# Fetching the packed rows and adjacency of a graph step three steps ahead instead of two

### What is the reference?

```python
def _graph_conv(x, adj, W, b):
    A = adj + jnp.eye(n)
    deg = jnp.sum(A, axis=-1)
    dinv = jnp.where(deg == 0, 0.0, deg_safe ** (-0.5))
    norm_adj = dinv[:, :, None] * A * dinv[:, None, :]
    support = jnp.einsum('bnd,de->bne', x, W)
    return relu(jnp.einsum('bnm,bme->bne', norm_adj, support) + b)
...
for g, idx in enumerate(GROUPS):
    h = _graph_conv(x_g, adj_g, W1[g], b1[g])
    out_g = _graph_conv(h, adj_g, W2[g], b2[g])
    fused = fused.at[:, idx, :].add(norm_w[g] * out_g)
...
x = x + graph(layernorm(x), adj, ...)
# experts: top 2 of 8 by softmax(x @ Wr + br); each is gelu(layernorm(x) W1 + b1) W2 + b2
x = x + experts(layernorm(x), ...)
```

### What was edited?

`load_pack(j)` fetches the packed rows and adjacency of step j. Its two waits, its buffers and its transfers are as before. Ahead of the loop it is now called for step 2 as well, and inside the loop for step i+3 instead of i+2. The call in the loop stands, as before, ahead of SyncE's wait for the result of step i. So the fetch of step 3 now comes ahead of the wait for result 0, and each further one moves ahead of one more such wait.

```diff
             sp.wait_ge(nt_out, 16 * 5)
-            done = 0
+            load_pack(2)
             for i, (g, q) in enumerate(QUADS):
                 p = ROWS[g]
-                if i + 2 < NQ:
-                    load_pack(i + 2)
+                if i + 3 < NQ:
+                    load_pack(i + 3)
```

### What does the profiler show before the change?

The page is one execution under the profiler, slowest core; times in us unless marked ns, Lnnn a source line. Parts: engine busy times, 40 slices in busy tenths (PEclk is TensorE's granted clock), DMA queues, the critical chain, the costliest instruction groups (busy, mean ns, idle before and its releaser), DMA issues.

```text
span 815.5 us, 27716 instructions
## 1 busy us (share of the span) xinstructions
PE 662.0 (81%) x9224; PEld 612.0 (75%) x9224; DVE 548.3 (67%) x1592; ACT 512.9 (63%) x1038; POOL 397.7 (49%) x524
## 2 busy tenths in 40 slices
PE   0178786867677941079999999999999999999996
PEld 0167666766553240069999999999999999999996
DVE  5815756637763365057788787878878787887875
ACT  2456535635211130068888888888888888888884
POOL 4000037677675714235555555556555554655654
PEclk9999987969966565579999999999999999999999
DMA  9882444573525712977777987789778979899960
GB/s 242 260 236 69 134 109 114 88 136 87 110 81 103 238 40 60 232 280 237 240 243 233 331 306 236 236 297 335 235 236 292 342 241 386 250 388 359 385 218 24
DMA packets 116503, 176.69 MB, mean 217 GB/s; under 512 B 27948, under 2 KB 83005, under 8 KB 115568
## 3 DMA queue, kind: packets, MB, share of 16 engines
q1 hardware_dynamic: 98448, 154.65, 59.5%
q0 software_dynamic: 16000, 20.61, 9.7%
q10 hardware_dynamic: 2016, 0.95, 1.0%
HBM read 206.52 MB, written 32.75 MB: 293 GB/s over the span
## 4 chain that ended last, share of the span: by engine, by line
PE 64%; DVE 14%; DMA 11%; SPq 4%; ACT 3%; issue 2%; ACTq 1%; POOL 0%; POOLq 0%; DVEq 0%
PE bank L948 9%; PE bank L950 9%; PE bank L949 9%; PE bank L965 8%; PE bank L964 8%; PE bank L963 8%; DMA npack<-nt 7%; PE bank L935 2%; PE bank L959 2%; PE bank L882 2%; PE bank L883 2%; DMA pay_rows<-padding 2%; DVE stat L1062 2%; DVE gpost L1230 1%; PE bank L801 1%
## 5 line engine op out<-in xcount | busy, mean ns | idle before, releaser
L593 POOL DMA_INDIRECT out<-pay x156 | 163.8, 1050 | 193.8 <-DVE pay L1350 139.8
L1355 DVE SCALAR_TENSOR_TENSOR pay<-pay 128x512 f16<-128x512 f32 x312 | 218.2, 700 | 52.6 <-ACT pay L755 52.5
L750 ACT ACTIVATE pay<-bank 128x512 f32<-128x512 f32 x312 | 186.4, 597 | 61.6 <-PE bank L950 60.6
L551 POOL DMA_INDIRECT pay_rows<-pay,slot x128 | 127.0, 993 | 173.0 <-DVE slot L1182 135.2
L755 ACT ACTIVATE pay<-pay 128x512 f16<-128x512 f32 x312 | 193.9, 622 | 0.0
L948 PE MATMUL bank<-pay,stage 128*128 128x128 f16 x624 | 113.6, 220 | 1.0 <-DVE pay L1355 0.9
L950 PE MATMUL bank<-pay,stage 128*128 128x128 f16 x624 | 113.5, 220 | 0.0
L949 PE MATMUL bank<-pay,stage 128*128 128x128 f16 x624 | 113.5, 220 | 0.0
L964 PE MATMUL bank<-pay 128*128 128x128 f16 x624 | 112.6, 219 | 0.0
L950 PE MATMUL bank<-pay 128*128 128x128 f16 x624 | 112.6, 219 | 0.0
L965 PE MATMUL bank<-pay 128*128 128x128 f16 x624 | 112.6, 219 | 0.0
(11 more groups left out here) (202 smaller groups left out, 1702.4 us busy)
## 6 DMA issues: line engine op xcount, KB each, us to landing
stage<-w_blocks SPq DMA_DIRECT2D x156, 544.0 KB
pay<-w_blocks SPq DMA_DIRECT2D x156, 544.0 KB
pay<-pay_rows SPq DMA_DIRECT2D x158, 66.5 KB, 3.9
pay<-in_x SPq DMA_DIRECT2D x3, 2048.0 KB, 12.5
w_blocks<-split_w SPq DMA_DIRECT2D x8, 512.0 KB
out<-pay POOLq DMA_INDIRECT x156, 3.9
stage<-in_L_ffn_W SPq DMA_DIRECT2D x1, 2048.0 KB
stage<-in_L_ffn_W SPq DMA_DIRECT2D x4, 512.0 KB
```

What stands on the lines that cost most here:

```text
L551: nc.gpsimd.indirect_dma_start(out=pay_dram, out_offset=bass.IndirectOffsetOnAxis(ap=slot[:, n:n + 1], axis=0), in_=pay[:, n, :], in_offse ...
L593: nc.gpsimd.indirect_dma_start(out=out_rows, out_offset=bass.IndirectOffsetOnAxis(ap=prow[s][:, TOKEN:TOKEN + 1].bitcast(I32), axis=0), in ...
L750: nc.scalar.activation(hid[v % 4], bank[2 + v % 4][:, :], ACT.Gelu, scale=1.0 / S4096).then_inc(gelu_ready, 1)
L1355: V.scalar_tensor_tensor(out=hl[v % 4], in0=hid[v % 4], scalar=S64, in1=hh[v % 4], op0=ALU.mult, op1=ALU.subtract).then_inc(split_ready, 1)
```

### How long did it take before?

| | before |
|---|---|
| median of three executions | 820.89 us |
| the profiled execution | 817.24 us |
| its span in the trace | 815.5 us |
| TensorE busy over the span | 662.0 us (81%) |
| VectorE busy over the span | 548.3 us (67%) |
| share of the chain that ended last: DMA npack<-nt | 7% |
| stretch 76 to 238 us (graph steps): TensorE busy | 123.5 of 162 us |
| stretch 76 to 238 us: VectorE busy | 103.6 of 162 us |
| granted TensorE clock, 127 to 139 us | 0.76 |
| granted TensorE clock, 259 to 287 us | 0.50 |

### What happened to the run time?

The kernel now needs 3.0% less time.

| | before | after |
|---|---|---|
| median of four executions | 820.96 us | 796.92 us |
| lowest and highest | 818.2, 821.92 us | 795.39, 798.66 us |
| ratio to before | | 0.9703, 95% interval 0.9672 to 0.9734 |
| the profiled execution | 817.24 us | 798.66 us |
| its span in the trace | 815.5 us | 796.9 us |

The kernel became 24.0 us faster by the medians. The two profiled executions differ by 18.6 us only: the one of before, 817.24 us, is one apart from the four and faster than all of them, and the one of after is the slowest of its four. So the traces serve to find where the time went, and the medians to say how much it was.

The account below looks back on a forecast made before the run. The prediction took a loop through SyncE to bound the graph steps, with GpSimd as second limit. The last normalisation would move from 287.23 to about 259 us, so 820.9 - 28 = 793 us, range 783 to 804 us.

Parts of the forecast that it names:

- The wait for the fetch vanishes: Graph steps: with the fetch issued a whole step earlier, VectorE's 45.6 us of idle time for landings over 14 steps vanish.
- Nothing is added: Graph steps: no other wait takes the place of the 45.6 us of removed fetch waits.
- About 30 us for the steps: Graph steps: of at most 38.5 us that can go, about 30 us are taken as gained.
- The bound of 38.5 us: Graph steps, 76 to 238 us: TensorE is busy 123.5 of 162 us, so at most 38.5 us can go.
- GpSimd as the second limit: GpSimd's scatters and group sums: start some 8 us earlier, sums end 15 to 20 us earlier, at about 255 us.
- The sum: Whole kernel: 820.9 - 28 = 793 us, with a range from 783 to 804 us.
- nothing changes: Behind the last normalisation, at about 259 us, and the last scatters that move with it: no further change in time.

### Why was the prediction right, and where it was off?

**The main cause.** The kernel is 24.0 us faster (820.96 to 796.92 us) because VectorE no longer waits in every graph step for a fetch that was issued after the result of the step before. In the stretch from 76 to 238 us VectorE stood 45.6 us for the packed adjacency before the change and 0.0 us after it; a step took 12.3 us and takes 9.5 us (over steps 0 to 8). TensorE also ran faster there: over these eight steps its busy time, for nearly the same number of products, fell from 78.9 to 69.0 us, and its granted clock rose from 0.89 to 0.98. With three steps ahead only up to the fetch of step 10 the kernel took 808.91 us, with it only from the fetch of step 11 on 809.12 us, against 822.24 us for the kernel before beside them: each half brings 13 us, whether GpSimd's scatters of finished rows start earlier (104.4 us) or not (112.7 against 113.7 us). That sets aside the explanation that GpSimd's earlier start makes the gain.

**The wait for the fetch vanishes: right.** The argument was that the two buffers do not forbid the earlier fetch, because TensorE is done with them early enough, and that the result's store is not held back. The idle time before VectorE expands the fetched adjacency is 0.0 us, and the result's store is issued 0.03 us after ScalarE has finished the result (in step 9 at 168.55 us).

**"Nothing is added": this step failed.** The forecast was that the waits for the fetches vanish and no other wait takes their place. But a wait of 20.7 us appeared in step 9. The statistics that VectorE takes there need the results of group 0 (the first group of nodes), which GpSimd adds to x by one accumulating transfer; GpSimd issues it behind 32 scatters of the first chunk, at 146.9 us, and its 1600 KB take 16.0 us to land, while VectorE is ready at 142.3 us. The trace of the kernel before held the warning: this sum landed at about 172.4 us, and the statistics that need it began at 174.46 us. VectorE's wait of 10.9 us for the fetch hid another that ended less than 2 us before it. The prediction looked at GpSimd's start, at two idle times and at its last sums, not at the sum in the middle.

**About 30 us for the steps: mis-sized for that reason.** The forecast took at most 38.5 us, the time in which TensorE was idle in the stretch, and of it about 30. The last result is taken 21.6 us earlier (236.14 instead of 257.7 us). By step 8 the lead was 22 us, at step 9's statistics 11.5 us, and the rest won it back. When the needed nodes of group 0 were summed in a transfer of their own (576 KB, landing in 7.1 us), step 9 went on 9.4 us earlier and the last result came another 8.7 us earlier, together 30.2 us. That is the forecast number, but it does not confirm the size: VectorE still stood 11.8 us at step 9 in that run, and what the steps gain without any such wait was not run. The bound of 38.5 us is not firm either, since it took TensorE's busy time as fixed, and that fell by 10 us over steps 0 to 8 alone. When, in the changed kernel, the statistics and the routing work that need the sum were moved two steps later instead, the last result came 5.9 us earlier and the kernel took 792.31 us: 13.9 us were won at step 11, and 8 us went into the longer steps behind it.

**GpSimd as the second limit: right in kind, not yet reached.** The forecast was that GpSimd's scatters start some 8 us earlier, its sums end 15 to 20 us earlier, and the last statistics still wait for the expert weights, to begin at about 259 us. Its first scatter starts 8.6 us earlier. The last pair of sums is issued only 11.4 us earlier; of what is missing, 3.6 us are two waits for the landing of earlier sums, which took 6.2 and 6.1 instead of 4.4 us each, by a cause that stays open. In the changed kernel the last statistics begin at 265.7 us and are still released by the expert weights. With group 0's sum split in two transfers they waited 4.6 us for the last sum (792.42 us), and with the sums of groups 2 to 4 placed between the scatters as well that wait was gone and the kernel took 786.12 us. So GpSimd's chain became the limit as soon as the steps gained more.

**The sum.** 793 us were predicted, 796.92 us measured. The 28 us that the last statistics were to come earlier were 21.5 us. Behind them "nothing changes" was nearly so: the last scatters keep their lead (21.4 us). The padding rows on the chain behind them took 18.4 us to land in the profiled execution of the changed kernel and 13.9 us in that of the kernel before; the fetch after them took 3.5 instead of 4.8 us, and the two traces differ by 18.6 us at the end. The longer landing is seen without the change too: with the fetches as before and only the routing work moved, the same rows took 18.4 us as well, in a kernel of 822.15 us. The medians, 24.0 us apart, lie 2.5 us above the lead that the traces show at the last statistics, and executions of one kernel scatter by 3 to 4 us. So part of the nearness to 793 us is luck, not the quality of the terms.

### What carries over to other kernels?

When the wait that ends last in a loop is removed, look in the old trace for what landed just before it: here a semaphore that was satisfied 2 us early cost nothing there and became the next wait. Look above all at engines that issue many transfers in order, where one that a step needs can stand behind dozens that it does not need. Such a wait can be shortened by bringing a part of the result first, or by moving the work that needs it. The first brought the last result 8.7 us earlier and the second 5.9 us, as the moved work made the later steps longer; the two kernels still took the same time (792.42 and 792.31 us), since the first then stood behind GpSimd's last sums.

### What did the runs show of the hardware?

The accumulating transfer of group 0 took long: 1600 KB in 17.1 us in the kernel before and 16.0 us after, and 576 KB in 7.1 us. The Trainium skill, "DMA: Bandwidth & Descriptors", section "Anatomy of one DMA — SWDGE (gpsimd) path", gives a fit of 2.0 us plus the bytes over 436 GB/s for one transfer issued by GpSimd; an estimate by it is 5.8 us for 1600 KB and 3.4 us for 576 KB. Here the measured times decide: they are over twice that, in a stretch where the transfer adds to what stands in SBUF and runs beside GpSimd's scatters. Which of the two costs the time was not separated.

A fetch beside the sum took twice as long. In the kernel before, SyncE's fetch at 164.81 us took 9.05 us to land beside GpSimd's sum, where the one of the same shape at 151.72 us, issued 3.6 us ahead of the sum, took 4.22 us. By the Trainium skill, "DMA: Bandwidth & Descriptors", section "Issuing engines are not separate DMA queues", the transfers of all engines share the same 16 DMA engines; the trace agrees.

The new wait also cost clock. Windows of the kernel after, around it (length, then busy time of PE, PEld, DVE, ACT and POOL; granted clock, DMA share, GB/s):

```profile
146.00:150.00 4.00, 2.62 (x25) 2.39 (x23) 0.00 (x0) 1.36 (x2) 3.77 (x2) 1.00 0.10 34
150.00:154.00 4.00, 0.00 (x0) 0.00 (x0) 0.00 (x0) 0.00 (x0) 3.02 (x4) 0.82 1.08 126
154.00:158.00 4.00, 0.00 (x0) 0.00 (x0) 0.00 (x0) 0.00 (x0) 3.09 (x4) 0.50 1.43 175
...
166.00:170.00 4.00, 1.68 (x4) 1.27 (x5) 3.79 (x18) 2.12 (x6) 3.09 (x4) 0.50 0.24 69
170.00:174.00 4.00, 3.75 (x19) 3.28 (x18) 3.69 (x12) 3.83 (x10) 3.09 (x4) 0.62 0.51 120
```

TensorE ran at the full 2.4 GHz (1.00) before it stood still, at 1.2 GHz (0.50) when it went on, and four products of 128x288 that had taken 1.16 us together at 144 us took 2.26 us at 168 us. The kernel before lost clock at this place too, in its wait for the fetch: 0.60 from 170 to 174 us.

Where the waits were removed, the clock was higher. Steps 0 to 8, kernel before and kernel after, same columns:

```profile
64.34:162.70 98.36, 78.92 (x529) 69.21 (x528) 62.09 (x201) 55.19 (x124) 35.72 (x34) 0.89 0.43 106
...
64.87:141.06 76.19, 68.97 (x524) 61.05 (x523) 61.37 (x201) 55.05 (x123) 27.67 (x28) 0.98 0.47 123
```

Of the 22 us that these steps became shorter, TensorE's busy time makes up 10 and its idle time 12. How much of the gain hangs on the clock was not separated.
